# Query projection of centred tokens, with the scale, the bias and the head mask put in behind it

**Profile.** One profiled execution on the slowest core, in us unless ns is written; L12 is line 12 of the kernel. 1 busy time (PEld: TensorE's weight loads), 2 busy tenths in 40 slices (PEclk: granted clock), 3 DMA queues, 4 the chain that ended last, 5 costly groups with the idle time before them and its releaser, 6 DMA issues.

```text
span 153.6 us, 3140 instructions; the slowest of 8 cores (152.6 to 153.6 us)
## 1 busy us (share of the span) xinstructions
PE 144.9 (94%) x1293; PEld 140.4 (91%) x1294; DVE 118.0 (77%) x216; ACT 83.9 (55%) x147; POOL 12.9 (8%) x34
## 2 busy tenths in 40 slices
PE   7999899998999999999999999999999899988990
PEld 7998799998998999999999999999999799865990
DVE  0435643769879999879399998999979759759982
ACT  3266655669578478761655683517563434645400
POOL 5200000000000000020000001148000100300000
PEclk9999999999999999999999999999999999999999
DMA  7799999996000000019999700362718000000000
GB/s 98 246 313 316 350 321 330 346 318 245 0 4 0 2 0 0 4 19 262 259 294 348 256 4 0 60 213 30 241 23 256 0 6 0 4 0 0 0 4 18
DMA packets 4333, 19.93 MB, mean 130 GB/s; under 512 B 864, under 2 KB 992, under 8 KB 2400
## 3 DMA queue, kind: packets, MB, share of 16 engines
q1 hardware_dynamic: 4176, 19.73, 41.8%
q10 hardware_dynamic: 144, 0.01, 0.1%
HBM read 19.68 MB, written 0.07 MB: 129 GB/s over the span
## 4 chain that ended last, share of the span: by engine, by line
PE 81%; DVE 10%; ACT 5%; issue 2%; POOL 0%; DVEq 0%; POOLq 0%
PE ps L434 10%; PE ps L440 10%; PE ps L435 9%; PE ps L400 9%; PE ps L404 9%; PE ps L396 8%; PE ps L303 4%; PE ps L323 4%; PE ps L476 2%; PE ps L513 2%; PE ps L522 2%; PE ps L372 2%; DVE cr_lo L909 2%; DVE ct_lo L903 2%; PE ps L347 1%
## 5 line engine op out<-in xcount | busy, mean ns | idle before, releaser
L434 PE MATMUL ps<-p_hi,cr_hi 128*128 128x264 f32 x120 | 30.9, 289 | 0.0
L435 PE MATMUL ps<-p_hi,cr_lo 128*128 128x264 f32 x120 | 30.4, 284 | 0.0
L435 PEld LDWEIGHTS ps<-p_hi,cr_lo 128*128 128x128 f32 x120 | 22.6, 189 | 0.0
L434 PEld LDWEIGHTS ps<-p_hi,cr_hi 128*128 128x128 f32 x120 | 22.6, 188 | 0.0
L396 PE MATMUL ps<-qp_hi,ct_hi 128*128 128x264 f32 x128 | 21.7, 290 | 0.4 <-ACT qp_hi L686 0.3
L400 PE MATMUL ps<-qp_hi,ct_lo 128*128 128x264 f32 x128 | 21.1, 286 | 0.9 <-DVE ct_lo L903 0.9
L404 PE MATMUL ps<-qp_lo,ct_hi 128*128 128x264 f32 x128 | 20.8, 284 | 0.0
L692 ACT ACTIVATE sc<-ps 128x264 f32<-128x264 f32 x32 | 12.5, 391 | 14.4 <-PE ps L404 13.8
L440 PE MATMUL ps<-p_lo,cr_hi 128*128 128x264 f32 x120 | 19.5, 284 | 0.0
L400 PEld LDWEIGHTS ps<-qp_hi,ct_lo 128*128 128x128 f32 x128 | 17.6, 188 | 1.4 <-DVE ct_lo L903 1.4
L396 PEld LDWEIGHTS ps<-qp_hi,ct_hi 128*128 128x128 f32 x128 | 17.7, 188 | 1.0 <-issue 0.8
(11 more groups left out here) (203 smaller groups left out, 241.7 us busy)
## 6 DMA issues: line engine op xcount, KB each, us to landing
cr_raw<-in_ctx_r SPq DMA_DIRECT2D x4, 1024.0 KB, 24.4
ct_raw<-in_ctx_t SPq DMA_DIRECT2D x3, 1024.0 KB, 14.9
wq_sb<-in_wq SPq DMA_DIRECT2D x4, 256.0 KB, 6.5
wkt_sb<-in_wkt SPq DMA_DIRECT2D x2, 512.0 KB, 9.5
w_q_sb<-in_w_q SPq DMA_DIRECT2D x1, 1024.0 KB, 6.3
w_k_sb<-in_w_k SPq DMA_DIRECT2D x1, 1024.0 KB, 9.9
wv_sb<-in_wv SPq DMA_DIRECT2D x1, 1024.0 KB, 14.0
wo_sb<-in_wo SPq DMA_DIRECT2D x1, 1024.0 KB, 15.9
```

Source lines behind the costliest of these rows:

```text
L434: pe.matmul(o, cr_hi[:, t, d], hi, start=t == 0, stop=False)
L435: pe.matmul(o, cr_lo[:, t, d], hi, start=False, stop=False)
```

**Starting point.**

- time, median of 3 runs: 155.87 (155.22 to 156.13)
- the profiled execution's own time: 155.35
- its span on the slowest core; spans of the 8 cores: 153.6; 152.6 to 153.6
- busy TensorE, weight load: 144.9 (94%), 140.4 (91%)
- busy VectorE, ScalarE, GpSimd: 118.0 (77%), 83.9 (55%), 12.9 (8%)
- granted TensorE clock, mean of each core: 0.996 to 1.0

**Reference program.**

```python
def _layernorm(x, axis=-1, eps=1e-05):
    m = jnp.mean(x, axis=axis, keepdims=True)
    v = jnp.var(x, axis=axis, keepdims=True)
    return (x - m) / jnp.sqrt(v + eps)

# cross attention: q = _layernorm(x); k = v = ctx (2 x 2048 x 512); 16 heads of 32
qh = (q @ Wq + bq).reshape(Bq, Qlen, N_HEAD, D_HEAD).transpose(0, 2, 1, 3)
kh = (k @ Wk + bk).reshape(Bq, Klen, N_HEAD, D_HEAD).transpose(0, 2, 1, 3)
...
logits = jnp.einsum('bhqd,bhkd->bhqk', qh, kh) / np.sqrt(D_HEAD).astype(np.float32)
attn = jax.nn.softmax(logits, axis=-1)
...
x = x + _L0_xattn_ref(...)   # then a linear-attention stage and a channel mix
```

**Patch.** The projection reads the centred tokens `cen0` in place of `xn0`; half of its first tile is issued ahead of the variance matmul, and the rest of both tiles right behind it. The reciprocal of the root is multiplied in behind the projection, and one `scalar_tensor_tensor` a tile adds the bias and multiplies by a 0/1 head mask to make `q_blk`, all on VectorE; ScalarE's share of this is gone, and so is the memset of `q_blk`. Of the warm-ups behind the variance, eight are gone and three became two. The key bias product of the first half moves from context tile 5 to ahead of the first logits, and the banks of query tiles 2 and 3 change places.

```diff
@@ constants, buffers
-Q_BANKS = (0, 1, 2, 3)
+Q_BANKS = (0, 1, 3, 2)
...
-        xn0 = place("xn0", [P, KT, TP])
+        q_raw = place("q_raw", [P, KT, TQ])
+        head_of = place("head_of", [P, HPT])
@@ TensorE
                 for i in range(MPH):
                     m = h * MPH + i
-                    pe.wait_ge(S["q_set"], HPT // 2 * (m + 1))
-                    pe.wait_ge(S["q_set_act"], HPT // 2 * (m + 1))
+                    pe.wait_ge(S["q_set"], m + 1)
...
-            def key_bias():
+            def key_bias(h):
 
                 pe.wait_ge(S["bk_set"], 1)
-                for m in range(KT):
-                    i = m % MPH
-                    last = pe.matmul(ps[:, 2 + m // MPH, i * GC:(i + 1) * GC], bk_rep[:, m, :],
+                for i in range(MPH):
+                    m = h * MPH + i
+                    last = pe.matmul(ps[:, 2 + h, i * GC:(i + 1) * GC], bk_rep[:, m, :],
                                      q_blk[:, m, :, :].rearrange("p j t -> p (j t)"), start=True, stop=True)
                 last.then_inc(S["c_mm"], 1)
...
-            def queries(m):
+            def queries(m, ins=range(KT)):
 
                 pe.wait_ge(in_wq[m], 16)
-                for kt in range(KT):
-                    last = pe.matmul(ps[:, Q_BANKS[m], m * TP:(m + 1) * TP], wq_sb[:, m, kt, :], xn0[:, kt, :],
+                for kt in ins:
+                    last = pe.matmul(ps[:, Q_BANKS[m], m * TP:(m + 1) * TP], wq_sb[:, m, kt, :], cen0[:, kt, :],
                                      start=kt == 0, stop=kt == KT - 1)
-                last.then_inc(S["q_mm"], 1)
+                    if kt == KT - 1:
+                        last.then_inc(S["q_mm"], 1)
...
             warm_up(WARM_UPS // 2)
+            pe.wait_ge(S["cen_set"], 1)
+            pe.wait_ge(S["zero_set"], 1)
+            queries(0, range(KT // 2))
             variances(0, 2)
-            warm_up(WARM_UPS + 2)
-            pe.wait_ge(S["xn_set"], 1)
-            for m in range(MPH):
+            queries(0, range(KT // 2, KT))
+            for m in range(1, MPH):
                 queries(m)
-            warm_up(WARM_UPS // 2)
+            warm_up(WARM_UPS // 3)
             absorbed(0)
+            key_bias(0)
...
                 if t == LATE_ABSORBED:
                     absorbed(1)
-                    key_bias()
+                    key_bias(1)
@@ ScalarE
-            def query_heads(m):
-
-                act.wait_ge(S["q_mm"], m + 1)
-                for j in range(HPT // 2, HPT):
-                    o = slice(HD * j, HD * (j + 1))
-                    act.activation(q_blk[o, m, j, :], tokens(Q_BANKS[m])[o, m, :], ACT.Identity,
-                                   bias=colt[o, BQ, m:m + 1]).then_inc(S["q_set_act"], 1)
...
-            act.wait_ge(S["in_cols"], 16)
-            act.wait_ge(S["zero_set"], 2)
-            for m in range(MPH):
-                query_heads(m)
             context_t_high(0)
...
-                if t == LATE_QUERIES:
-                    for m in range(MPH, KT):
-                        query_heads(m)
...
-                    act.wait_ge(S["c_mm"], 1)
+                    act.wait_ge(S["c_mm"], HALVES)
@@ VectorE
                 link(dve.reciprocal(std0[:, 3, :], std0[:, 2, :]))
-                dve.tensor_tensor(xn0[:, :, 0:TQ], cen0[:, :, 0:TQ], tiles_over(std0[:, 3, :], KT), ALU.mult).then_inc(S["xn_set"], 1)
...
             dve.memset(eps[:, :], EPS).then_inc(S["eps_set"], 1)
+            link(dve.memset(head_of[:, :], 0.0))
+            for j in range(HPT):
+                head_of_set = mark(dve.memset(head_of[HD * j:HD * (j + 1), j:j + 1], 1.0))
             dve.wait_ge(S["in_x"], 16)
-            dve.wait_ge(S["zero_set"], 2)
...
                 dve.wait_ge(S["q_mm"], m + 1)
-                for j in range(HPT // 2):
-                    o = slice(HD * j, HD * (j + 1))
-                    dve.tensor_scalar(q_blk[o, m, j, :], tokens(Q_BANKS[m])[o, m, :], colt[o, BQ, m:m + 1], None,
-                                      ALU.add).then_inc(S["q_set"], 1)
+                link(dve.tensor_tensor(q_raw[:, m, :], tokens(Q_BANKS[m])[:, m, :], std0[:, 3, :], ALU.mult))
+                dve.wait_ge(S["dve_chain"], head_of_set)
+                dve.scalar_tensor_tensor(q_blk[:, m, :, :], tiles_over(q_raw[:, m, :], HPT), colt[:, BQ, m:m + 1],
+                                         over(head_of[:, :], TQ), ALU.add, ALU.mult).then_inc(S["q_set"], 1)
@@ GpSimd
-            pool.memset(xn0[:, :, TQ:TP], 0.0).then_inc(S["zero_set"], 1)
-            pool.memset(q_blk[:, :, :, :], 0.0).then_inc(S["zero_set"], 1)
+            pool.memset(cen0[:, :, TQ:TP], 0.0).then_inc(S["zero_set"], 1)
```

More of the change, by code:

```diff
@@ L212, in perceiver @@
         S = {n: sem(n) for n in (
-            "in_x xn_set q_set_act in_cols in_const in_bv eps_set avg_set ones_set pad_set dve_chain act_chain mix_set bk_set "
+            "in_x in_cols in_const in_bv eps_set avg_set ones_set pad_set dve_chain act_chain mix_set bk_set "
             "res_set mean_mm cen_set sq_set var_set var_mm std_set q_mm q_set qp_mm qp_hi_set qp_lo_set c_mm "
@@ L788, in _ @@
             act.wait_ge(S["o_mm"], 2)
-            act.wait_ge(S["zero_set"], 3)
+            act.wait_ge(S["zero_set"], 2)
             for j in range(HPT // 2, HPT):
@@ L1071, in _ @@
             softmax_sums(0)
-            dve.wait_ge(S["zero_set"], 3)
+            dve.wait_ge(S["zero_set"], 2)
             own_heads()
```

**After the run.** The kernel now needs 0.96% less time.

| | before | after |
|---|---|---|
| time, median of 15 runs each | 155.53 | 153.95 |
| ratio after to before, 95% interval | | 0.9904 (0.9881 to 0.9926) |
| the profiled execution's own time | 155.35 | 153.86 |
| its span on the slowest core; spans of the 8 cores | 153.6; 152.6 to 153.6 | 152.1; 150.8 to 152.1 |
| busy TensorE, VectorE, ScalarE | 144.9, 118.0, 83.9 | 143.0, 118.0, 81.2 |

The change makes the kernel 1.0% faster, 1.58 between the medians. Ratios compare fast executions only (of the 15 after, the one of 157.06 counts as slow and is left out), while the medians hold all. In three of the 15 executions after (155.29, 155.51 and 157.06) the slowest core had a mean granted TensorE clock of 0.989; the other twelve took 153.55 to 154.74. The experiment with the key weights landed later comes back to this.

What follows compares the result with a forecast made beforehand. TensorE bounds the start, so the first logits matmul's issue counts. The start 1.5 earlier and the key bias (0.5 saved, 0.2 paid) sum to 1.8 less; 0.2 taken off leaves 1.6 less, 154.3 us, range 153.4 to 155.1.

Steps and rivals of the forecast that it cites:

- The start 1.5 earlier, because the key weights then bind near 8.7: Start: key weights land near 8.7, so the absorbed product starts near 8.8 in place of 10.32, 1.5 earlier.
- The variance chain set back by at most 0.5: Start: half of tile 0 projected ahead of the variance delays its chain by at most 0.5; reciprocal ready near 7.8.
- Two VectorE operations of about 0.30 each: Behind the projection: two operations of about 0.30 each and their hand-over make tile 0 ready near 8.5.
- Half of the key bias costs 0.2 ahead of the logits: Ahead of the first logits: half the key bias costs 0.2 there and takes 0.5 out of the middle.
- 0.2 taken off, because VectorE is nearly full later: Later stretch: VectorE busy 18.99 of 20 us at 44 to 64, so 0.2 of the 1.8 may not arrive.
- Removed warm-ups are worth nothing more; they filled a wait: Start: taking out warm-ups adds no gain of its own, because they only filled a wait.
- the sum: Whole kernel: gains at the start and from the key bias add to 1.8 less, if the rest shifts whole.
- Slower, by a variance that waits behind the query weights: Start: query weights landing 2 to 3 us after centred tokens slip the chain, end near 157; slower 0.03.

Runs made afterwards that it cites:

- the six experiments: Changed kernel: old projection place 155.13, key bias late 154.97, key weights late 156.15; kernel before: key bias divided 155.52, key weights late 155.85, no warm-ups before absorbed product 155.26.

**Why the prediction was right, and where its steps missed.**

The prediction was 154.3 with a range of 153.4 to 155.1, 1.6 below before; measured were 153.95 and a ratio of 0.9904 (0.9881 to 0.9926), 1.58 between the medians. The direction, the size and the main mechanism hold; four of the steps do not, and two losses were left out.

**The main cause.** The query projection no longer waits for the variance, its root and its reciprocal. Undoing that alone in the changed kernel (with the eight warm-ups back that stand under the root and the reciprocal) put the absorbed product (the product of the queries with Wk, which the first logits need) from 8.72 back to 10.05 in the mean of the eight cores and the time to 155.13, half of the gain. The other parts are the divided key bias, 0.45 on the path with a time of 155.52 against 155.75 (ratio 0.9978) when done alone, and one warm-up fewer of the three ahead of the absorbed product, 0.19. With the projection undone the absorbed product still came 0.27 earlier than before the change; beside the warm-up, that is mostly a first query matmul 0.14 earlier, which lies within the scatter. Together 1.33 + 0.27 - 0.20 + 0.45 = 1.85 at the first logits matmul behind the second absorbed product (25.22 against 27.07), where the 0.20 is what the start gives back between the absorbed product and the first logits. The spans show 1.73 of it, the medians 1.58. How the time itself divides is known less well than the stages: with the projection's place undone the spans are 1.12 longer than after, the timed ratios differ by 0.47% (0.73), each with an interval of 0.2% either way.

**The start 1.5 earlier, because the key weights then bind near 8.7: right.** They landed at 8.66 in the mean and the absorbed product started at 8.72 (10.32 before, 1.60 earlier). On the slowest core the first tile of the masked queries was ready at 8.06 and the absorbed product waited for the load until 9.03, so up to 0.9 more is locked behind it on that core. With the key weights loaded behind 256 KB of other weights the changed kernel's absorbed product moved by 1.30 and its ratio to before rose to 0.9993, while in the kernel before it did not move (10.32 to 10.28). The Trainium skill's page "DMA: Bandwidth & Descriptors", section "Queues, rings and completion order", says that each DMA engine takes its descriptors in ring order; by that a load put ahead of the key weights delays them. These runs agree in direction: with 256 KB ahead, the key weights landed 1.2 and 1.3 later.

**The variance chain set back by at most 0.5: right.** Its matmul started at 5.95 in place of 5.50 in the mean of the cores, and the reciprocal was ready at 7.49 in place of 7.22. Less of the delay arrives because the matmul's own row is shorter, 0.42 in place of 0.73 on the slowest cores.

**Two VectorE operations of about 0.30 each: mis-sized, without effect.** They took 0.19 and 0.35 with 0.04 between them, and tile 0 was ready at 8.06, not near 8.5; the key weights came later than either. The Trainium skill, "VectorE: DVE Perf Modes", section "The TRN2 errata — SBUF-src ops pay a fixed extra latency per instruction", gives (N + 151)/0.96 ns for a float32 tensor_tensor. That makes an estimate of 295 ns for 132 columns, and this trace has 298 for the squares of the centred tokens. The masked operation of the same 132 columns took 356.

**Half of the key bias costs 0.2 ahead of the logits: wrong, it costs nothing.** With the key bias divided (and two banks exchanged) and nothing else changed in the kernel before, the step from the absorbed product to the first logits stayed at 2.31 in the mean of the cores. Without it, TensorE waited 0.34 for ScalarE's rounding there, and a group of matmuls that stands ready starts 0.16 before the product's row ends; the half key bias fills just these 0.50 (12.12 to 12.62 on core 3). The term is 0.45 and not 0.3.

**0.2 taken off, because VectorE is nearly full later: wrong.** From the second absorbed product's logits to the transposes of the maxima it is 18.46 before and 18.45 after, so what was won arrives whole at 43.67 against 45.53, near the start of the stretch in which VectorE was busy for 18.99 of 20 microseconds (18.43 after). From there to the end it is 107.52 before and 107.65 after, and 107.51 to 107.74 in the six experiments, so the 0.13 lost there is within their scatter.

**"Removed warm-ups are worth nothing more; they filled a wait": wrong for the three behind the queries.** In the kernel before, tile 0 of the queries with their bias was complete before the last query matmul ended, and the three warm-ups were pure delay. Taking only them out moved the absorbed product by 0.64, of which 0.57 is theirs when it is counted from the first query matmul (1.88 in place of 2.45), and the time from 155.61 to 155.26, ratio 0.9977 (0.9963 to 0.9991). The one of them that the change removes is worth a third, 0.19. The eight behind the variance stood under the root and the reciprocal; they were not taken out alone, and on the slowest core before at most 0.2 lies between the scaled tokens (7.67) and the first query matmul (7.87).

**What the sum left out:** the first logits moved by 1.39, 0.20 less than the absorbed product. About half of that is the product itself: behind its wait for the load its row is 2.07 long in place of 1.97 on seven of the eight cores. The rest is the first context tile, which now binds as well on cores 0 and 4 (0.4 each); on the slowest core ScalarE waited 1.53 for it, and it cost 0.06. The close hit is in part luck: the terms that came out better than forecast (0.1 at the absorbed product, 0.15 at the key bias, 0.2 not lost to VectorE) add up to 1.85 with the 0.20 lost here, and 1.73 of it shows in the spans and 1.58 in the medians.

**What the forecast did not look at:** without the fillers, a late load costs more than its delay. With the key weights loaded behind 256 KB, one core of the changed kernel had TensorE idle for 2.77 before the absorbed product; the granted clock fell to 0.50, and the product took 3.73 in place of 2.07. Of the 15 timed executions of the changed kernel three (155.29, 155.51, 157.06) had their slowest core at a mean clock of 0.989, and in none of the 55 executions of the kernel before that the ratios of the experiments compare was a core below 0.991. Where in those three the clock fell is not shown, as no trace was kept of them.

**Slower, by a variance that waits behind the query weights: it did not come about.** On core 5 of the changed kernel the first query matmuls waited 0.73 for their weights and started at 5.61; its reciprocal was ready at 7.60. The latest reciprocal of the eight cores was ready at 8.02, on core 7, against 7.42 before, and the absorbed product still waited for the key weights there.

**What to carry to other kernels.**

A product with a matrix doesn't have to wait for a scale of its columns' tokens: project the centred data beside the chain that makes the scale, and put scale, bias and mask in at the eviction, which is paid anyway. Before counting such a gain, look for the next thing that the freed product waits for; here it was a load whose landing had 1.6 of slack before (8.75 against 10.32) and 0.06 after, so the order of the loads now decides: 256 KB put ahead of it took the ratio back to 0.9993. An earlier key load was not tried. And a filler matmul costs its length as soon as what it fills for is ready early: check each group of them against the landing of the operand behind it, and put real work that is due later (here half of the key bias) in its place. Look at the late landings too before taking a filler out: on the one core here whose TensorE stood idle for 2.77 the granted clock fell to 0.50.

**What the runs showed of the hardware.**

A load's landing time depends on what is queued ahead of it, and it scatters: 256 KB moved ahead of the key weights made them land 1.2 to 1.3 later in the mean, in a stretch in which the page of the changed kernel shows 216 to 341 GB/s (at 316 GB/s, 256 KB would be 0.83). The eight cores of the changed kernel's profiled execution saw the first key weights land between 8.1 and 9.3, and with the scaled tokens projected and the loads in the same order one core saw them at 10.5. In the kernel before, with slack against that, the absorbed product did not follow the landing in its profiled execution; in the changed one it followed core by core, from 8.24 to 9.38.

The granted TensorE clock read 1.00 in every stretch of the first 110 us on the slowest core of both kernels, also in the changed one from 8 to 12, where TensorE was busy for only 3.12 of 4.00. So in that execution the nine warm-ups that the change takes out were not needed for the clock. They may be needed when the load is late: with the key weights loaded behind 256 KB, TensorE of the changed kernel's core 7 was busy for 0.10 of the 2.00 from 8 to 10, and the clock read 0.77, 0.50 and 0.88 in the next three stretches of 2.00 before it was back at 1.00. In the kernel before, with a landing as late on its core 7 (10.8) and its three warm-ups in place, TensorE was busy for 2.00 and 1.65 of the 2.00 from 8 and from 10, and the clock stayed at 1.00. No run put the warm-ups back into the changed kernel.

On seven of the eight cores of the changed kernel the first matmul of the absorbed product, behind its wait, took 380 ns, where the median of the 32 is 276; in the kernel before, without a wait, none took over 278 on any core.
